# Three row buffers and earlier weight requests in self attention, and a changed order of steps in cross attention

## The chip, the cores and the metric

The kernel runs on one core of one Trainium2 chip. The metric is the time of one execution on the device, in microseconds (us); lower is better.

## What is computed

The reference is one layer on `x` (128 batches x 32 tokens x 256) with a context `ctx` (128 x 257 x 256), all float32. `_layernorm` has no weights.

```python
x = x + xattn(_layernorm(x), ctx, ctx, W_Q, W_K, W_V, W_O)   # 16 heads of 64, softmax over 257 keys
x = x + attn(_layernorm(x), Wq, bq, ..., Wf, bf)             # 16 heads of 16, 32 keys, ALiBi bias
x = x + ffn(_layernorm(x), w_router, w_gate, w_up, w_down)   # 32 experts, top 1, 160 slots each

def ffn(x):
    probs = softmax(xt @ w_router);  top1 = argmax(probs);  gate = probs[top1]
    pos = running count of the tokens with the same expert;  accepted = pos < 160
    buf[expert, pos] = xt            # rows gathered by expert
    y = (silu(buf @ w_gate) * (buf @ w_up)) @ w_down
    return xt + where(accepted, y[slot] * gate, 0)
```

## The kernel before

The program has four blocks, one after another: `prepare`, `cross_attention`, `self_attention` and `experts`. In each, every engine runs a list of its own, written out by hand in order, and the lists meet only at semaphores: TensorE (PE in the profile) multiplies and transposes, VectorE (DVE) and ScalarE (ACT) empty its banks, GpSimd (POOL) works between buffers, and SyncE (SP) asks for nearly all transfers, in the order of its own list. An instruction that waits holds up all that stands behind it on its engine.

`prepare` loads the projections, normalises the first group's tokens, turns (transposes) the last context row of each batch (`c_last`, L116 to L118 and L156 to L159) and the key weights (L165 to L171), and splits float32 operands into a high and a low part, which cross attention multiplies in three passes.

`cross_attention` works through 16 groups of 8 batches. For a batch, GpSimd subtracts the last context row from the other 256 (`subtract`, L356), TensorE turns the result (`turn_c`, L659), ScalarE and VectorE write its two parts (`ct_high`, `ct_low`), TensorE makes four blocks of scores (`scores`, L688), VectorE takes their maxima (`maxs`), ScalarE the exponentials (`exps`), GpSimd scales them (`scale`), TensorE turns them (`turn_p`) and mixes the context (`attend`). `batches` (L468, L584, L750) holds batches 1 to 7 of a group; `between` (L485, L604, L764) ends a group and begins the next one: its queries and its batch 0, then the output product of the old group for its two halves (`out_project`, L742). The next group's tokens are normalised during batch 5, turned by TensorE (`turn_x`, L722), and their two parts `xnt` are written in batch 6 (L472 and L588). The eight matmul banks go round in four rings of two (`order`, L216), and each use of a bank waits until its last use has been emptied.

`self_attention` takes 256 tokens at a time in 16 steps, with the stages of several steps in one round r: TensorE's list for a round is the keys, queries and values of step r + 1, the turn of the probabilities of step r (`turn_prob`, L1390), `count` of step r - 2, `mix` of step r (L1403), the turn of the normalised token rows of step r - 1 (`turn_2`, L1427), the scores of step r + 1, `turn_o`, the router and `out_project`. The value rows go to memory and back in another layout (`spread_v`, L962: a store `v_d` and four loads `v_bd`), and `mix` waits for them. A token row (`row`, L889) holds the normalised token, the sum, the gate and the token number; `norm_2` (L1133) and `sum_z` (L1033) write it, `store_z` stores its middle part, and `scatter` (L1041) sends it to its expert's slot in `buf_d` by an indirect transfer of GpSimd. There are two such rows, so `norm_2` of step i waits for the scatter of step i - 2 (L1136). In each round SP asks for one expert's weights, 768 KB, after the value rows and the store (L994).

`experts` then multiplies the 32 experts' rows, with the weights of the first 16 loaded by then.

Of the kernel before, what the change touches and what calls it, by code (L numbers as in the profile page):

```python
# [20 lines left out]
ALU = mybir.AluOpType  # L21
# [34 lines left out]
def prepare(nc, ins, wq, wq_raw, wkt, wv, wo, wo_raw, cxt, xnt, craw, clast, half, eps, minus, ident, empty, c_in, l_in, late_in):  # L56


    with ExitStack() as ctx:
# [54 lines left out]
        def _(act):  # L114
            nc.scalar.dma_start(x_in[:, :, :], x_rows[0]).then_inc(x_ld, 16)
            nc.scalar.dma_start(cx[:, :], ins["ctx"][:, LM, :]).then_inc(cx_in, 16)  # L116
            act.wait_ge(cx_turned, 1)
            nc.scalar.activation(cxt[:, :, :].rearrange("p c b -> p (c b)"), c_ps[:, 0:KC * NB], ACT.Copy)  # L118
            act.wait_ge(wq_in, 16)
            nc.scalar.activation(wq[:, 0, :], wq_raw[:, 1, :], ACT.Copy, scale=DK ** -0.5).then_inc(wq_hi, 1)  # L120
            act.wait_ge(x_turned, 1)
            nc.scalar.activation(xnt[:, 0], x_ps[:, :], ACT.Copy).then_inc(xnt_hi, 1)
            for n in range(NP // PP):
                act.wait_ge(wk_turned, n + 1)
                nc.scalar.activation(wkt[:, 0, n * PP:(n + 1) * PP, :].rearrange("p a d -> p (a d)"), wk_ps[n][:, :], ACT.Copy).then_inc(wk_hi, 1)

# [26 lines left out]
        @block.tensor  # L153
        def _(pe):
            pe.wait_ge(const_in, 16)
            pe.wait_ge(cx_in, 16)  # L156
            for c in range(KC):
                mm = pe.transpose(c_ps[:, c * NB:(c + 1) * NB], cx[:, c * P:(c + 1) * P], ident[:, :])
            mm.then_inc(cx_turned, 1)  # L159
            pe.wait_ge(xn_done, 1)  # L160
            for c in range(KC):
                for t in range(KC):
                    mm = pe.transpose(x_ps[:, c * GT + t * P:c * GT + (t + 1) * P], x_in[:, t, c * P:(c + 1) * P], ident[:, :])
            mm.then_inc(x_turned, 1)
            pe.wait_ge(wk_in, 16)  # L165
            for n in range(NP // PP):
                for a in range(PP):
                    p = n * PP + a
                    for c in range(KC):
                        mm = pe.transpose(wk_ps[n][:, (a * KC + c) * P:(a * KC + c + 1) * P], wview[:, c, 2 * p:2 * p + 2, :], ident[:, :])  # L170
                mm.then_inc(wk_turned, 1)  # L171


def cross_attention(nc, ins, wq, wq_raw, wkt, wv, wo, wo_raw, cxt, xnt, craw, clast, half, eps, minus, ident, empty, c_in, l_in, late_in, scratch):
# [3 lines left out]
    with ExitStack() as ctx:  # L178
# [128 lines left out]

        @block.sync
        def _(sp):
            def store_x1(g):  # L310
                sp.wait_ge(*emptied(g, ("out", 1)))
                sp.sem_inc(passed_sp, 1)
                sp.dma_start(x1_rows[bass.ds(g, 1)].rearrange("g p c d -> p (g c) d"), xg[:, :, :]).then_inc(x_out, 16)
# [36 lines left out]
            store_x1(G - 1)  # L350
# [4 lines left out]
        def _(pool):  # L355
# [38 lines left out]
            def group(g, last=False):  # L394
                for b in range(GB):
                    if b + 2 < GB:
                        subtract(g, b + 2)
                    elif not last:
                        subtract(g + 1, b + 2 - GB)
                    split_c(g, b)  # L400
                    if b == 0:
                        last_rows(g)
# [18 lines left out]
        def _(act):  # L421
# [102 lines left out]
        def _(dve):  # L524
# [44 lines left out]
            def add_out(g, t):  # L569
                if t == 0:  # L570
                    dve.wait_ge(x_in, (g + 1) * 16)
                dve.wait_ge(*filled(g, ("out", t)))
                dve.tensor_tensor(xg[:, t, :], bank_of(("out", t))[:, 0:D], xg[:, t, :], ALU.add).then_inc(empties["m"], 1)
# [10 lines left out]
            def batches(g):  # L584
                for b in range(1, GB):
                    maxs(g, b, 0)
                    maxs(g, b, 1)
                    if b == LB + 1:  # L588
                        for c in range(KC):
                            low(xnt[:, 1, c, :], xnt[:, 0, c, :], ("xt", c), xt_hi, g * KC + c + 1)  # L590
                    maxs(g, b, 2)
# [12 lines left out]
            def between(g, n):  # L604
# [23 lines left out]
                if g is not None:  # L628
                    add_out(g, 0)
# [7 lines left out]
                if g is not None:  # L637
                    add_out(g, 1)
# [9 lines left out]
        def _(pe):  # L648
# [93 lines left out]
            def out_project(g, t):  # L742
                pe.wait_ge(*emptied(g, ("e", NP - 2)))
                pe.wait_ge(*emptied(g, ("e", NP - 1)))
                pe.wait_ge(*bank_free(g, ("out", t)))
                product(bank_of(("out", t))[:, 0:D],
                        [(heads[:, i, p, t * P:(t + 1) * P], wo[:, j, p * D:(p + 1) * D])
                         for i, j in PASSES for p in range(NP)]).then_inc(fills["m"], 1)
# [15 lines left out]
            def between(g, n):  # L764
# [25 lines left out]
                if g is not None:  # L790
# [4 lines left out]
                    out_project(g, 0)  # L795
# [9 lines left out]
                else:  # L805
                    pe.wait_ge(*emptied(g, ("out", 0)))
                    pe.sem_inc(fills["m"], 1)
                    pe.sem_inc(empties["m"], 1)  # L808
# [3 lines left out]
                if g is not None:  # L812
                    out_project(g, 1)
# [20 lines left out]
def self_attention(nc, ins, scratch, w_expert, we_in, ident, out):  # L834
# [3 lines left out]
    with ExitStack() as ctx:  # L838
# [6 lines left out]
        HV = HD + 1  # L845
# [43 lines left out]
        row = sb("token_row", [P, 2, KC, RW])  # L889
# [34 lines left out]
        z_out = [sem(f"z_out{s}") for s in range(2)]  # L924
# [14 lines left out]
        sent = [sem(f"sent{s}") for s in range(2)]  # L939
# [11 lines left out]
        def _(sp):  # L951
# [24 lines left out]
            def store_z(i):  # L976
                sp.wait_ge(z_ok, i * 2 + 2)
                sp.dma_start(out_rows[i], row[:, i % 2, :, D:2 * D]).then_inc(z_out[i % 2], 16)
# [17 lines left out]
            for s in range(2):  # L996
                sp.wait_ge(z_out[s], G // 2 * 16)

        @block.gpsimd
        def _(pool):  # L1000
# [32 lines left out]
            def sum_z(i):  # L1033
                s = i % 2
                pool.wait_ge(xn2_ok, i + 1)
                if i >= 2:
                    pool.wait_ge(z_out[s], i // 2 * 16)
# [3 lines left out]
            def scatter(i):  # L1041
                s = i % 2
                pool.wait_ge(slot_ok, i + 1)
                pool.wait_ge(z_ok, i * 2 + 2)
                for t in range(KC):
                    pool.indirect_dma_start(out=scratch["buf"], out_offset=bass.IndirectOffsetOnAxis(ap=slot_s[:, s, t:t + 1], axis=0),
# [26 lines left out]
            for s in range(2):  # L1073
                pool.wait_ge(sent[s], G // 2 * 16 * KC)

        @block.scalar
        def _(act):
# [55 lines left out]
            def norm_2(i):  # L1133
                act.wait_ge(shift2_ok, i + 1)
                if i >= 2:
                    act.wait_ge(sent[i % 2], i // 2 * 16 * KC)  # L1136
                    act.wait_ge(xt2_full, i - 1)
                for c in range(KC):
                    op = nc.scalar.activation(row[:, i % 2, c, 0:D], x2[:, c, :], ACT.Identity, scale=rstd2[:, c, :], bias=shift2[:, c, :])
# [57 lines left out]
        def _(dve):  # L1197
# [77 lines left out]
            def give_slots(i):  # L1275
# [15 lines left out]
                dve.reciprocal(row[:, s, :, GATE:TOK], esum[:, s])  # L1291
# [37 lines left out]
        def _(pe):  # L1329
# [97 lines left out]
            def turn_2(i):  # L1427
# [3 lines left out]
                turn(xt2_b, row[:, i % 2, :, 0:D]).then_inc(xt2_full, 1)  # L1431
# [367 lines left out]
```

## Time and profile before

| | |
|---|---|
| median of 3 runs | 1829.06 us (1823.3 to 1839.34) |
| the profiled execution | 1829.99 us |
| its span, from the first to the last instruction | 1828.2 us |
| TensorE busy in the span | 1707.2 us, 93% |
| VectorE, ScalarE, GpSimd busy | 1106.6, 1059.6, 764.5 us |
| granted TensorE clock, mean | 0.977 of full speed |
| mean rate of all transfers | 82 GB/s |

The times in the views are us from the start of the span. "Busy" of TensorE counts the time in which a matmul is in its pipeline; "idle before" names what ended the idle time just before an instruction.

### The profile page before, as it was taken

The page shows a single profiled execution, that of the slowest core. Times are in us where ns is not written, and L with a number is a line of the kernel's source. Part 1 is how long each engine was busy: PE and PEld are TensorE (multiplying, and loading weights), DVE is VectorE, ACT ScalarE, POOL GpSimd, SP SyncE. Part 2 cuts the span into 40 slices and gives each one's busy share as a digit, 9 for nine tenths or more (in the row PEclk, how much of TensorE's full clock was granted, in tenths as well). Part 3 has the DMA queues.
Part 4 walks back from the last instruction along what each step waited for, and adds up shares of the span by engine and source line. Part 5 has one row for each costly group of instructions (what it writes and reads, how often), then busy time and mean ns, then how long its engine had stood idle before and what let it go on. Part 6 is the DMA issues. An engine that isn't in the chain of part 4 may idle for free. (4 is left out here: it accounts for less than half of the span.)

```text
span 1828.2 us, 43724 instructions
## 1 busy us (share of the span) xinstructions
PE 1707.2 (93%) x14346; PEld 1496.3 (82%) x14346; DVE 1106.6 (61%) x2457; ACT 1059.6 (58%) x2675; POOL 764.5 (42%) x787
## 2 busy tenths in 40 slices
PE   6999999999999999999999999999996989885897
PEld 5888888888989888888888888988884877774787
DVE  5666666666675666666666666665663777673222
ACT  4656566666666665656666666666562666552221
POOL 3625253443526161625243342525251555553233
PEclk9999999999999999999999999999998999996899
DMA  4313122121213030213122121313022555553592
GB/s 151 81 33 79 31 70 52 49 59 42 69 32 81 26 84 26 78 36 74 45 57 58 43 64 38 70 32 83 23 53 64 143 165 166 170 164 104 189 329 79
DMA packets 110173, 150.54 MB, mean 82 GB/s; under 512 B 27912, under 2 KB 75788, under 8 KB 109648
## 3 DMA queue, kind: packets, MB, share of 16 engines
q1 hardware_dynamic: 103568, 135.97, 26.7%
q0 software_dynamic: 4480, 12.14, 1.7%
q10 hardware_dynamic: 1984, 0.92, 0.2%
q8 instruction: 43, 0.70, 0.2%
q14 instruction: 98, 0.80, 0.2%
HBM read 113.49 MB, written 37.04 MB: 82 GB/s over the span
## 5 line engine op out<-in xcount | busy, mean ns | idle before, releaser
L368 POOL TENSOR_TENSOR cs<-craw,cs 128x512 fp32r<-128x512 f32 x128 | 165.6, 1294 | 670.8 <-ACT cs L451 670.8
L656 PE MATMUL s_bank<-ct,qu 128*128 128x258 f32 x3072 | 430.8, 289 | 1.7 <-ACT prob L462 1.4
L656 PEld LDWEIGHTS s_bank<-ct,qu 128*128 128x128 f32 x3072 | 385.3, 189 | 25.9 <-issue 20.0
L462 ACT ACTIVATE prob<-s_bank,negmax 128x257 f32<-128x257 f32 x512 | 242.9, 477 | 257.8 <-DVE negmax L554 255.1
L656 PE MATMUL u_bank<-pt,cs 128*128 128x512 f32 x1536 | 379.5, 395 | 0.3 <-ACT pt L426 0.3
L656 PEld LDWEIGHTS u_bank<-pt,cs 128*128 128x128 f32 x1536 | 280.1, 188 | 58.9 <-ACT pt L426 0.5
L554 DVE TENSOR_REDUCE negmax<-s_bank 128x1 f32<-128x257 f32 x512 | 210.7, 421 | 190.6 <-PE s_bank L656 190.5
L373 POOL TENSOR_TENSOR prob<-prob,rinv 128x1024 f32<-128x1024 f32 x112 | 212.1, 1894 | 116.3 <-DVE rinv L558 115.9
L531 DVE TENSOR_TENSOR pt<-pt_bank,pt 128x512 fp32r<-128x512 f32 x256 | 173.3, 682 | 3.0 <-ACT pt L426 2.9
L361 POOL TENSOR_TENSOR craw<-craw,clast 128x512 f32<-128x512 f32 x128 | 164.4, 1285 | 0.0
L550 DVE TENSOR_SCALAR u<-u_bank,c_last_group 128x512 f32<-128x512 f32 x128 | 96.0, 750 | 104.2 <-ACT u L445 104.1
L445 ACT ACTIVATE u<-u_bank,c_last_group 128x512 f32<-128x512 f32 x128 | 88.2, 689 | 108.7 <-PE u_bank L656 108.7
L426 ACT ACTIVATE pt<-pt_bank 128x512 fp32r<-128x512 f32 x256 | 139.0, 601 | 11.3 <-PE pt_bank L704 11.3
L704 PE MATMUL pt_bank<-identity,prob 128*128 128x128 f32 x1024 | 133.5, 273 | 10.5 <-DVE prob L563 9.5
L704 PEld LDWEIGHTS pt_bank<-identity,prob 128*128 128x128 f32 x1024 | 114.8, 141 | 14.6 <-issue 14.2
L738 PE MATMUL pt_bank<-u,w_v 128*64 128x256 f32 x1024 | 124.6, 385 | 1.5 <-DVE u L550 1.2
L531 DVE TENSOR_TENSOR ct<-m_bank,ct 128x512 fp32r<-128x512 f32 x128 | 88.4, 691 | 51.6 <-ACT ct L426 51.6
L656 PE MATMUL m_bank<-x_norm_t,w_q 128*128 128x256 f32 x768 | 108.5, 292 | 0.1
L531 DVE TENSOR_TENSOR qu<-s_bank,qu 128x512 fp32r<-128x512 f32 x128 | 82.5, 686 | 38.2 <-ACT qu L426 38.1
L462 ACT ACTIVATION_READ_ACCUMULATOR prob<-s_bank,negmax 128x1 f32 x512 | 101.0, 197 | 4.5 <-issue 4.4
L656 PEld LDWEIGHTS m_bank<-x_norm_t,w_q 128*128 128x128 f32 x768 | 98.6, 194 | 6.1 <-DVE ct L531 0.4
L656 PE MATMUL m_bank<-w_o,heads 128*128 128x256 f32 x768 | 98.7, 285 | 2.0 <-PEq L808 1.0
(170 smaller groups left out, 2662.1 us busy)
## 6 DMA issues: line engine op xcount, KB each, us to landing
craw<-in_ctx SPq DMA_DIRECT2D x128, 256.0 KB, 2.6
w_expert<-in_w_ffn SPq DMA_DIRECT2D x32, 768.0 KB, 7.5
clast<-in_ctx SPq DMA_DIRECT2D x128, 128.0 KB, 3.1
buf_d<-empty_rows SPq DMA_DIRECT2D x16, 642.5 KB, 5.8
rows<-buf_d SPq DMA_DIRECT2D x32, 257.0 KB, 3.6
v_d<-v_sb SPq DMA_DIRECT2D x16, 272.0 KB, 2.3
v_bd<-v_d SPq DMA_DIRECT2D x64, 68.0 KB
x_next<-in_x SPq DMA_DIRECT2D x16, 256.0 KB, 2.6
```

Of the source, the lines that this page charges most:

```text
L361: pool.tensor_tensor(craw[:, b % CS, :, :], craw[:, b % CS, :, :], clast[:, b % 2, :].unsqueeze(1).broadcast_to([P, KC, D]), ALU.subtract) ...
L368: pool.tensor_tensor(cs[:, s, 1, :, :], craw[:, b % CS, :, :], fp(cs[:, s, 0, :, :]), ALU.subtract).then_inc(c_split, 1)
L373: pool.tensor_tensor(prob[:, b % 2, :, 0:LM], prob[:, b % 2, :, 0:LM], rinv[:, b % 2, :].unsqueeze(2).broadcast_to([P, RT, LM]), ALU.mult) ...
L426: nc.scalar.activation(out, held(what, out), ACT.Copy).then_inc(done, 1)
L445: nc.scalar.activation(u_rows(b, 0), bank_of(("u", b, 0))[:, :], ACT.Identity, bias=clg[:, 0, b:b + 1]).then_inc(u_act, 1)
L462: nc.scalar.activation(prob[:, b % 2, r, :], bank_of(("s", b, r))[:, 0:LK], ACT.Exp, bias=negmax[:, b % 2, r:r + 1], accum_out=rowsum[:, b ...
L531: dve.tensor_tensor(out, held(what, out), fp(hi), ALU.subtract).then_inc(empties_of(what), 1)
L550: dve.tensor_scalar(u_rows(b, 1), bank_of(("u", b, 1))[:, :], clg[:, 1, b:b + 1], None, ALU.add).then_inc(empties["u"], 1)
L554: dve.tensor_reduce(negmax[:, b % 2, r:r + 1], bank_of(("s", b, r))[:, 0:LK], AX.X, ALU.max, negate=True).then_inc(s_max, 1)
L656: mm = pe.matmul(out, w, m, start=first and i == 0, stop=last and i == len(terms) - 1)
L704: mm = pe.transpose(out[:, r * P:(r + 1) * P], prob[:, b % 2, r, c * P:(c + 1) * P], ident[:, :])
L738: mm = pe.matmul(bank_of(("e", p))[s * DK:(s + 1) * DK, 0:GT], wv[:, c * H * DK + h * DK:c * H * DK + (h + 1) * DK], u[:, c, :, h, :], sta ...
```

## The change

In `self_attention` there are RB = 3 rows instead of two, each with semaphores of its own for its scatter and its store; `norm_2` and `sum_z` wait for what used the row three steps ago. The slot numbers keep two buffers, and `give_slots` keeps its wait for the scatter two steps back. SP asks for the expert weights of a round when both halves of `p_t` are copied, ahead of the value rows and the store.

```diff
-        row = sb("token_row", [P, 2, KC, RW])
+        row = sb("token_row", [P, RB, KC, RW])
...
                     load_xb(r + 1)
+                if 0 <= r < NW:
+                    sp.wait_ge(pt_ok, (r + 1) * KC)
+                    load_experts(nc.sync, ins, w_expert, we_in, r)
+                if 0 <= r + 1 < G:
                     spread_v(r + 1)
                 if 0 <= r - 1 < G:
                     store_z(r - 1)
-                if 0 <= r < NW:
-                    load_experts(nc.sync, ins, w_expert, we_in, r)
...
             def norm_2(i):
                 act.wait_ge(shift2_ok, i + 1)
-                if i >= 2:
-                    act.wait_ge(sent[i % 2], i // 2 * 16 * KC)
-                    act.wait_ge(xt2_full, i - 1)
+                if i >= RB:
+                    act.wait_ge(sent[i % RB], i // RB * 16 * KC)
+                    act.wait_ge(xt2_full, i - RB + 1)
...
                 if i >= 2:
-                    dve.wait_ge(sent[s], i // 2 * 16 * KC)
+                    dve.wait_ge(sent[(i - 2) % RB], ((i - 2) // RB + 1) * 16 * KC)
```

In `cross_attention` the two parts of the next group's tokens are written ahead of the first two maxima and exponentials of batch 6. On GpSimd, batch 0 of a group runs the split, the last rows and the scaling first and then the subtraction for batch 2, which stood ahead of them. The last group's second output product takes the bank place of a context that isn't there, so it needs no wait for the first one.

```diff
                 for b in range(1, GB):
-                    exps(g, b, 0)
-                    exps(g, b, 1)
                     if b == LB + 1:
                         for c in range(KC):
                             high(g, xnt[:, 0, c, :], ("xt", c), xt_hi)
+                    exps(g, b, 0)
+                    exps(g, b, 1)
...
                 for b in range(GB):
+                    if b == 0:
+                        split_c(g, b)
+                        last_rows(g)
+                        scale(g, b)
+                        subtract(g, b + 2)
+                        continue
...
+        def second_out(g, n):
+
+            return (g, ("out", 1)) if n is not None else (g + 1, ("ct", 1))
```

VectorE's `low` and `maxs` are exchanged in the same way as ScalarE's `high` and `exps`. In `prepare`, the turn and the copy of `c_last` go behind those of the key weights, and GpSimd's subtractions for the first two batches, which opened `cross_attention`, now stand at the end of `prepare`:

```diff
+            for b in range(2):
+                pool.wait_ge(l_in[b], 16)
+                pool.wait_ge(c_in[b], 16)
+                pool.tensor_tensor(craw[:, b], craw[:, b], clast[:, b, :].unsqueeze(1).broadcast_to([P, KC, D]), ALU.subtract)
...
-            subtract(0, 0)
-            subtract(0, 1)
+
+            pool.sem_inc(c_less, 2)
```

## Rows read from the trace of the kernel before

**Rows 1.** View of stretches: cross attention; busy us by engine, clock, DMA share, GB/s
```profile
16.51:1396.84 1380.33, 1344.95 (x10304) 1179.66 (x10304) 883.31 (x1856) 867.39 (x2240) 565.40 (x451) 1.00 0.20 53
```

**Rows 2.** Waits of TensorE: who ended them, us in total, times, longest
```profile
PE bank L1333 <- ACT token_row L1139: 33.0, 14, 7.2
PE m_bank L665 <- DVE x_norm_t L531: 15.7, 16, 1.1
...
PE m_bank L656 <- PEq L808: 1.0, 1, 1.0
```

**Rows 3.** View of stretches: twelve rounds of self attention, two rows and the sum
```profile
1449.15:1462.97 13.82, 13.60 (x200) 11.91 (x198) 12.62 (x33) 9.60 (x23) 9.29 (x16) 1.00 0.65 196
...
1511.27:1525.06 13.79, 13.59 (x199) 11.91 (x198) 10.48 (x32) 9.71 (x23) 8.44 (x15) 1.00 0.61 175
...
sum 189.97, PE 168.71 PEld 147.26 DVE 138.66 ACT 116.19 POOL 110.02; mean PE 14.06 PEld 12.27 DVE 11.55 ACT 9.68 POOL 9.17
```

**Rows 4.** Timeline, last rounds of self attention: start, us, engine, instruction, idle before
```profile
1646.31 0.66 PE L1333 MATMUL bank<-identity,token_row 128*128 128x128 f32 x4 [2.22 <-ACT token_row L1139]
...
1663.03 1.12 PE L1333 MATMUL bank<-identity,token_row 128*128 128x128 f32 x4 [7.20 <-ACT token_row L1139]
...
1666.56 3.76 PE L1424 MATMUL bank<-w_f,o_t 128*128 128x256 f32 x8
...
1661.88 1.09 ACT L1139 ACTIVATE token_row<-x_tile,shift,rstd 128x256 f32<-128x256 f32 x2 [7.44 <-issue]
...
1655.77 0.19 POOL L1021 TENSOR_TENSOR shift<-mean_var,rstd 128x2 f32<-128x2 f32 x1
```

**Rows 5.** Timeline, the round from 1511.27 and the next: PE, ACT, SP
```profile
1528.88 1.16 PE L1412 MATMUL bank<-v_bd,p_t 128*32 128x68 f32 x64
...
1512.34 1.09 ACT L1125 ACTIVATE p_t<-bank 128x512 f32<-128x512 f32 x2
...
1519.31 1.81 SPq L974 DMA_DIRECT2D v_bd<-v_d  x4
```

**Rows 6.** Line L1499, the weight loads of self attention (15)
```profile
DMA to landing us min/median/max: 5.0/7.1/8.6
```

**Rows 7.** Transfers issued in self attention: count, size of one, median us to landing
```profile
v_d<-v_sb SPq DMA_DIRECT2D x15, 272.0 KB, 2.2
```

**Rows 8.** Timeline, batch 6 of a group: PE, DVE, ACT
```profile
82.43 0.66 PE L665 MATMUL m_bank<-identity,craw 128*128 128x128 f32 x4 [0.98 <-DVE x_norm_t L531]
82.85 1.69 PE L656 MATMUL s_bank<-ct,qu 128*128 128x258 f32 x12
...
81.95 0.76 DVE L531 TENSOR_TENSOR x_norm_t<-m_bank,x_norm_t 128x256 fp32r<-128x256 f32 x2 [0.91 <-ACT x_norm_t L426]
...
80.73 0.19 ACT L462 ACTIVATION_READ_ACCUMULATOR prob<-s_bank,negmax 128x1 f32 x1
```

**Rows 9.** Timeline, batch 1 of a group: POOL, PE's weight loads
```profile
129.56 1.28 POOL L361 TENSOR_TENSOR craw<-craw,clast 128x512 f32<-128x512 f32 x1
...
130.76 0.47 PEld L665 LDWEIGHTS m_bank<-identity,craw 128*128 128x128 f32 x4
```

**Rows 10.** Timeline, `prepare` and the first matmul of cross attention
```profile
3.69 0.43 SPq L96 DMA_DIRECT2D craw<-in_ctx  x1
...
13.77 2.47 DVE L150 TENSOR_TENSOR w_kt<-turn,w_kt 128x512 fp32r<-128x512 f32 x4
...
17.97 1.11 PE L665 MATMUL m_bank<-identity,craw 128*128 128x128 f32 x4 [4.69 <-POOL craw L361]
```

**Rows 11.** Line L96, the first two context loads
```profile
DMA to landing us min/median/max: 10.0/10.1/10.3
```

**Rows 12.** Timeline, slot numbers in two rounds, and the sum of the row
```profile
1453.53 1.18 DVE L1297 TENSOR_TENSOR slot_s<-slot_f,refused 128x2 int32<-128x2 f32 x1
...
1529.44 0.16 DVE L1297 TENSOR_TENSOR slot_s<-slot_f,refused 128x2 int32<-128x2 f32 x1
...
1453.51 1.18 POOL L1039 TENSOR_TENSOR token_row<-x_tile,token_row 128x512 f32<-128x512 f32 x1
```

More of the change, by code:

```diff
@@ L155, in _ @@
             pe.wait_ge(const_in, 16)
[L156 to L159, printed above, removed]
             pe.wait_ge(xn_done, 1)
@@ L171, in _ @@
                 mm.then_inc(wk_turned, 1)
+            pe.wait_ge(cx_in, 16)
+            for c in range(KC):
+                mm = pe.transpose(c_ps[:, c * NB:(c + 1) * NB], cx[:, c * P:(c + 1) * P], ident[:, :])
+            mm.then_inc(cx_turned, 1)
 def cross_attention(nc, ins, wq, wq_raw, wkt, wv, wo, wo_raw, cxt, xnt, craw, clast, half, eps, minus, ident, empty, c_in, l_in, late_in, scratch):
@@ L306, in turned_before, with store_x1 @@
             return (g - 1, ("ct", GB + b - CS)) if b < CS else (g, ("ct", b - CS))
+        def second_out(g, n):
+            return (g, ("out", 1)) if n is not None else (g + 1, ("ct", 1))
         @block.sync
         def _(sp):
-            def store_x1(g):
-                sp.wait_ge(*emptied(g, ("out", 1)))
+            def store_x1(g, n=True):
+                sp.wait_ge(*emptied(*second_out(g, n)))
                 sp.sem_inc(passed_sp, 1)
@@ L567, in e_low, with add_out @@
                 low(heads[:, 1, p, :], heads[:, 0, p, :], ("e", p), e_hi, g * NP + p + 1)
-            def add_out(g, t):
+            def add_out(g, t, at):
                 if t == 0:
                     dve.wait_ge(x_in, (g + 1) * 16)
-                dve.wait_ge(*filled(g, ("out", t)))
-                dve.tensor_tensor(xg[:, t, :], bank_of(("out", t))[:, 0:D], xg[:, t, :], ALU.add).then_inc(empties["m"], 1)
+                dve.wait_ge(*filled(*at))
+                dve.tensor_tensor(xg[:, t, :], bank_of(at[1])[:, 0:D], xg[:, t, :], ALU.add).then_inc(empties["m"], 1)
             def stats_next(g):
@@ L628, in between @@
                 if g is not None:
-                    add_out(g, 0)
+                    add_out(g, 0, (g, ("out", 0)))
                 if n is not None:
@@ L740, in head_values, with out_project @@
                 mm.then_inc(fills["pt"], 1)
-            def out_project(g, t):
+            def out_project(g, t, to):
                 pe.wait_ge(*emptied(g, ("e", NP - 2)))
                 pe.wait_ge(*emptied(g, ("e", NP - 1)))
-                pe.wait_ge(*bank_free(g, ("out", t)))
-                product(bank_of(("out", t))[:, 0:D],
+                pe.wait_ge(*bank_free(*to))
+                product(bank_of(to[1])[:, 0:D],
                         [(heads[:, i, p, t * P:(t + 1) * P], wo[:, j, p * D:(p + 1) * D])
@@ L794, in between @@
                         pe.sem_inc(empties["m"], 1 + NP)
-                    out_project(g, 0)
+                    out_project(g, 0, (g, ("out", 0)))
                 else:
@@ L804, in between @@
                     turn_c(n, 1)
[L805 to L808, printed above, removed]
                 if n is not None:
@@ L923, in self_attention @@
         v_in = [sem(f"v_in{s}") for s in range(2)]
-        z_out = [sem(f"z_out{s}") for s in range(2)]
+        z_out = [sem(f"z_out{s}") for s in range(RB)]
         aggr_ok, var_ok, rstd_ok, shift_ok, xn_ok = (sem(f"ln1_{n}") for n in ("aggr", "var", "rstd", "shift", "xn"))
@@ L938, in self_attention @@
             sem(n) for n in ("n_full", "place_ok", "taken_ok", "own_place", "late", "slot_ok"))
-        sent = [sem(f"sent{s}") for s in range(2)]
+        sent = [sem(f"sent{s}") for s in range(RB)]
         block = ctx.enter_context(nc.Block())
@@ L977, in store_z @@
                 sp.wait_ge(z_ok, i * 2 + 2)
-                sp.dma_start(out_rows[i], row[:, i % 2, :, D:2 * D]).then_inc(z_out[i % 2], 16)
+                sp.dma_start(out_rows[i], row[:, i % RB, :, D:2 * D]).then_inc(z_out[i % RB], 16)
             load_x1(0)
@@ L993, in _ @@
                     store_z(r - 1)
-                if 0 <= r < NW:
-                    load_experts(nc.sync, ins, w_expert, we_in, r)
-            for s in range(2):
-                sp.wait_ge(z_out[s], G // 2 * 16)
+            for s in range(RB):
+                sp.wait_ge(z_out[s], len(range(s, G, RB)) * 16)
         @block.gpsimd
@@ L1041, in scatter @@
             def scatter(i):
-                s = i % 2
+                s = i % RB
                 pool.wait_ge(slot_ok, i + 1)
@@ L1072, in _ @@
                     rstd_2(r)
-            for s in range(2):
-                pool.wait_ge(sent[s], G // 2 * 16 * KC)
+            for s in range(RB):
+                pool.wait_ge(sent[s], len(range(s, G, RB)) * 16 * KC)
         @block.scalar
@@ L1430, in turn_2 @@
                     pe.wait_ge(pt_ok, (i + 2) * KC)
-                turn(xt2_b, row[:, i % 2, :, 0:D]).then_inc(xt2_full, 1)
+                turn(xt2_b, row[:, i % RB, :, 0:D]).then_inc(xt2_full, 1)
             def router(i):
```

30 lines of the change are left out of this document (14 added, 16 removed).

## The prediction

> **What bounds the kernel now.** I read the view of stages first. In cross attention, 1380 of the 1828 us, TensorE is busy for 1344.95 us, 97% [rows 1]: whatever is to shorten this stage must take away one of TensorE's own waits, and a step put on another engine costs nothing so long as TensorE doesn't wait for it. So the second view is the list of TensorE's waits by what ended them, longest first [rows 2]. Three of its rows are touched by the diff: 33.0 us in 14 waits for the token rows that ScalarE normalises in self attention (L1139); 15.7 us in 16 waits, one for each group of cross attention, for the next group's normalised tokens; and one of 1.0 us for a bank before the last output product.
>
> The third view cuts self attention into rounds, from one transposition of probabilities (L1400) to the next. Twelve rounds take 189.97 us; the first of them, which has no wait for a token row, takes 13.82 us, with TensorE busy for 13.60 us at full clock [rows 3]. So the rounds have a floor near 13.8 us and stand at 15.8 on average. What keeps them there is the buffer: `norm_2` of round r writes row buffer r % 2 and waits until the scatter of two steps ago has left it. The chain of waits that ended last lies in the expert stage, which the diff leaves as it is: that stage is moved, not shortened.
>
> **The change part by part.** The sum is made against the profiled execution, 1829.99 us (span 1828.2), which is 0.9 us above the median of the three runs, 1829.06.
>
> *Three row buffers.* `norm_2`, the sum and the store now ask for a scatter or store that is one step older, about 13.8 us. The longest wait of the old form is 7.44 us [rows 4], so the older scatter is done by then, and what is left is TensorE's own 13.82 us per round: 12 x 13.82 = 165.84 against 189.97, a gain of 24.1. The next round loses its 2.22 us wait: 2.2. In the round after that ScalarE started `norm_2` at 1661.88, 7.44 us late; the next thing it needs is GpSimd's shift, finished at 1655.77 + 0.19 = 1655.96 [rows 4]. That is 5.9 us. From the transposition at 1663.03 to the end of the output product at 1666.56 + 3.76 = 1670.32 TensorE then ran at half its clock (1.12 us for a transposition that took 0.66 before, a granted clock of 0.5 of full speed), after it had stood idle for 7.20 us. With a wait of about 1.3 us in its place (the wait of 2.22 us was followed by full-speed work, 0.66) the 7.29 us shrink by between 0 and 3.6 us; ScalarE's copies in between don't shrink, so I take 2.5. Together 34.7. `give_slots` on VectorE keeps its wait for the scatter two steps back, since the slot numbers still have two buffers; it runs in the round after `norm_2` of the same tokens, so it had this wait already satisfied and still has.
>
> *Expert weights in mid-round.* SP (the sync engine's queue) asks for 768 KB once `p_t` is copied, and only then writes `v_d` and reads `v_bd`. Behind the new wait on SP stand those v parts, the store and the next x loads; TensorE waits for the v parts in `mix` of the next round. Take T as the start of a round. `p_t` is copied at T + 2.2 (1512.34 + 1.09 against 1511.27, the start of one of the rounds [rows 3]); the reads of `v_bd` began at T + 8.0 and take 1.81 us to issue; the next `mix` starts 3.8 us into the next round (1528.88 against 1525.06), so at T + 17.6 [rows 5]. If the weights are served wholly before the v parts, and take the longest landing of the old order, 8.6 us [rows 6], they are done at T + 10.8; `v_d` takes another 2.2 [rows 7], the four issues 1.81, and their landing, which no row gives, I set at the same 2.2: T + 17.0. That is hidden by 0.6 us even so; at the median of 7.1 by 2.1 us, and without any queueing by some 5 us. So it costs nothing, under the cover of nearly a whole round, and what it would cost without that cover is a rival below. The Trainium skill ("DMA: Bandwidth & Descriptors", Queues, rings and completion order) says that an SDMA engine takes the descriptors of one ring in order; by it the serial reckoning just made is the right one, and it also comes out hidden.
>
> *Next tokens' two parts ahead.* In batch 6 of a group ScalarE and VectorE now write `xnt` before the first two maxima and exponentials, not after. TensorE's wait of 0.98 us before the turn of a context (one in each group, 15.7 us in all) goes. What is late next: the maxima come 0.76 us later, as VectorE's two subtractions take that long, so the exponential that empties the first score bank ends at 80.73 + 0.19 + 0.76 = 81.68 instead of 80.92. The scores that want this bank started at 82.85 and now could at 82.85 - 0.98 = 81.87 [rows 8]. It is free by then, with 0.2 us to spare. From 0 (the whole gain given back) to 15.7 I take 14.9, which leaves 0.05 us a group for the narrow margin.
>
> *GpSimd's subtraction for batch 2 moved behind the scaling.* It was done before the group began and is now the last thing before TensorE wants it. The subtraction that now stands behind the scaling (that of batch 3) ran from 129.56 to 130.84, and TensorE's load for the turn of batch 2 began at 130.76 [rows 9]. With the signal I take 0.13 us a group, 2.1 us in all; the bounds are nothing and a whole subtraction, 1.28 us a group, 20. The subtraction of batch 3 moves by 1.28 us too, but TensorE asks for it only one batch later. SP's loads for batch 4 wait for the moved subtraction and so are asked for later; they are used by a subtraction behind the scaling of batch 1, and I cost them at nothing, under the cover of the whole of batch 1.
>
> *Start and end of cross attention.* The last-context transposition goes behind the key weights and GpSimd's first two subtractions move into `prepare`. Before, TensorE opened the stage at 17.97, after 4.69 us of waiting for a subtraction, though `prepare` ended at 13.77 + 2.47 = 16.24. The second context lands at 3.69 + 10.1 = 13.8 [rows 10, 11], so the two subtractions end near 15.1 (1.28 each), and the stage can open there. The gain lies between one subtraction, 1.3, and 17.97 - 15.1 = 2.9; I take 2.1. The last group's second output product gets a bank of its own: 1.0 [rows 2].
>
> Sum: 34.7 + 14.9 - 2.1 + 2.1 + 1.0 = 50.6. 1829.99 - 50.6 = 1779.4; I forecast 1779 us.
>
> **The rivals.**
>
> *VectorE becomes the bound of the rounds.* In the round without a wait, VectorE's slot numbers took 1.18 us beside GpSimd's sum of the row, which ran at the same moment and took 1.18 us; in another round they took 0.16 [rows 12]. Behind them VectorE scales the attention output `o_sb`, which TensorE turns next; TensorE lost 0.22 us in that round, 13.82 less 13.60 [rows 3]. With the third buffer this sum comes early in every round, so this meeting becomes the rule. One more operation held up by about 1 us a round would make TensorE's wait 0.9 us longer: 11 rounds x 0.9 = 10, so 1789 us. For it: 12.62 of that round's 13.82 us are VectorE's [rows 3]. Against it: the round I reckon with has one such meeting in it already. The Trainium skill ("SBUF — State Buffer", SBUF: two separate sides) states it as a rule: GpSimd and VectorE share a port pair, held for the whole of an instruction. The rows agree in size (1.18 beside 1.18); by that rule the sum stays as it is with the one meeting that the 13.82 holds, and is 1789 with a second.
>
> *The wait for `xnt` turns into one for a score bank.* If the late maxima cost as much as was saved, 14.9 goes: 1794 us. For it: a margin of 0.2 us. Against: the order of the rows above.
>
> *The rounds keep their length.* If `norm_2` only waits for something else (the shift, or VectorE behind `give_slots`), the 34.7 goes: 1814 us, within 1%. Against: the first of the twelve rounds, where all these stood and nothing waited.
>
> *The v parts come late, and it is slower.* Place: `mix`, which waits for `v_bd`. The point at which it begins to cost: weights that land more than 9.2 us after they are asked for (8.6 + 0.6). From there each microsecond costs one in each of 14 rounds; at 12.8 us the whole gain is gone, and at 14.2 us, twice the old median, it costs 5.0 x 14 = 70 us: 1849 us. For it: 768 KB stand in front of the v parts on one queue. Against: the longest landing seen was 8.6, with the x loads right behind.
>
> **How the numbers follow.** Forecast 62%, VectorE's bound 14%, the score bank 11%, rounds unchanged 9%, late v parts 4%. The forecast with every unknown at its best (2.9 at the start, 3.6 for the clock, no late subtraction, rounds at 13.60, which is 2.6 less) is 1772; with some play for the spread of the runs the range begins at 1768. Upward it takes in the two smaller rivals, to 1794, and the start and clock terms at their worst: 1800. What lies beyond (13%) is left out. A measurement of this kernel can tell about 1% from no change, 18 us. Faster by over 1% (below 1811) are the first three, 87%; within 1% the fourth, 9%; slower the last, 4%.
>
> **What would show it.** Right: TensorE's row for the token rows falls from 33.0 to about 4 (the last step still waits for the shift), the rounds stand at 13.6 to 14.0, the row for `xnt` is gone with no row of like size for a score bank or a context, self attention from its first load to its last scatter is about 35 us shorter, and the expert stage is as long as it was. Wrong: a row of TensorE for `v_bd` or `o_sb`, rounds over 14.5 us, waits of more than 0.3 us a group for a context from GpSimd's subtraction, or a slow clock between rounds where nothing waits.

## The result, and the profile after

The changed kernel takes 1763.66 us (median of 4 runs, 1762.77 to 1764.49) against 1827.86 us for the kernel before beside it: a ratio of 0.964, 95% interval 0.9595 to 0.9685. The profiled executions stand at 1762.77 against 1829.99 us, spans of 1761.0 and 1828.2: 67.2 us less, where the sum gave 50.6. The direction was right, the time lies below the range's lower end of 1768 us.

Where the 67.2 us went is told by two marks in the timeline of each kernel: the first load of `x_tile` by SP, with which self attention begins, and TensorE's first turn of gathered rows, with which the experts begin. First the kernel before:

```profile
1399.51 0.38 SPq L955 DMA_DIRECT2D x_tile<-x_d  x1
...
1694.42 0.70 PE L1658 MATMUL ebank<-identity,rows 128*128 128x128 f32 x2 [12.18 <-DMA rows<-buf_d]
```

The same two in the changed kernel:

```profile
1368.56 0.38 SPq L963 DMA_DIRECT2D x_tile<-x_d  x1
...
1628.27 0.71 PE L1668 MATMUL ebank<-identity,rows 128*128 128x128 f32 x2 [12.50 <-DMA rows<-buf_d]
```

Up to the first mark 30.95 us are gained, where the steps of the sum made 14.9 - 2.1 + 2.1 + 1.0 = 15.9. Between the marks the stage goes from 294.91 to 259.71 us: 35.2, forecast 34.7. The experts take 132.73 instead of 133.78. So nearly the whole miss, 15.05 of 16.6 us, lies in cross attention.

The list of TensorE's waits in the changed kernel (who ended them, us in total, times, longest), for [rows 2]:

```profile
PE bank L1343 <- ACT token_row L1149: 5.1, 2, 3.4
PE m_bank L677 <- POOL ct L420: 3.0, 1, 3.0
...
PE bank L1343 <- DVE o_sb L1245: 1.1, 6, 0.2
```

The row for `x_norm_t` is gone, that for the token rows has fallen from 33.0 to 5.1 us, the one ended by PEq is gone. Nothing of like size has come in their place: `o_sb`, the rival's operand, is 1.1 us in all.

One more row is gone, and that is the point of this case. In the kernel before it stood in the same list, fifth from the top:

```profile
PE pt_bank L704 <- DVE prob L563: 9.5, 15, 0.6
```

Once in each group but the last TensorE waited 0.6 us for VectorE's scaling of batch 7, the one batch in eight that VectorE scales. The diff doesn't touch this scaling, and I passed the row over. Its timeline in the kernel before, beside GpSimd:

```profile
92.79 2.23 DVE L563 TENSOR_SCALAR prob<-prob,rinv 128x256 f32<-128x256 f32 x4
...
92.80 1.29 POOL L361 TENSOR_TENSOR craw<-craw,clast 128x512 f32<-128x512 f32 x1
```

The instruction that runs at the same moment on GpSimd is the subtraction for batch 2 of the next group: the one that the change moves. In the changed kernel GpSimd is idle there, and the four scalings take half as long:

```profile
90.87 1.14 DVE L575 TENSOR_SCALAR prob<-prob,rinv 128x256 f32<-128x256 f32 x4
```

The rest of the profile answers to the rows of before as follows. The stage of cross attention, for [rows 1], by the view of stretches (length, busy us by engine, clock, DMA share, GB/s); TensorE is now busy for 99.4% of it (1341.89 of 1350.19 us):

```profile
15.71:1365.90 1350.19, 1341.89 (x10304) 1181.15 (x10304) 861.85 (x1856) 864.21 (x2240) 563.51 (x449) 1.00 0.21 55
```

Twelve rounds of self attention by the same view, two of them and the sum, for [rows 3]:

```profile
1418.13:1431.95 13.82, 13.59 (x199) 11.91 (x198) 12.62 (x33) 9.59 (x23) 9.28 (x16) 1.00 0.69 200
1431.95:1445.51 13.56, 13.56 (x199) 11.91 (x198) 12.03 (x33) 9.71 (x23) 9.09 (x16) 1.00 0.61 188
...
sum 164.11, PE 162.97 PEld 142.84 DVE 147.59 ACT 115.87 POOL 109.78; mean PE 13.58 PEld 11.90 DVE 12.30 ACT 9.66 POOL 9.15
```

The rounds alternate between 13.8 and 13.6 us (VectorE busy for 12.6 us in the longer, 12.0 in the shorter). VectorE's timeline in the two rounds shown:

```profile
1421.31 1.10 DVE L1304 TENSOR_SCALAR refused<-pos 128x2 f32<-128x2 f32 x1
...
1422.51 1.18 DVE L1307 TENSOR_TENSOR slot_s<-slot_f,refused 128x2 int32<-128x2 f32 x1
...
1435.08 0.88 DVE L1304 TENSOR_SCALAR refused<-pos 128x2 f32<-128x2 f32 x1
...
1436.06 1.19 DVE L1307 TENSOR_TENSOR slot_s<-slot_f,refused 128x2 int32<-128x2 f32 x1
```

The meeting of [rows 12], slot numbers beside GpSimd's sum of the row, stands in each of the twelve rounds (1.18 to 1.19 us). Ahead of it stands a second one: `refused` beside GpSimd's `x_plus_bias`, 1.10 us here in the longer round and 0.88 in the shorter, against 0.17 in the last rounds. TensorE waits 0.2 us for `o_sb` in the longer rounds alone.

Batch 6 of the first group, timeline of PE, DVE and ACT, for [rows 8]: the parts come first, and neither the turn of the context nor the scores behind it wait.

```profile
78.23 0.66 ACT L438 ACTIVATE x_norm_t<-m_bank 128x256 fp32r<-128x256 f32 x2
79.12 0.74 DVE L543 TENSOR_TENSOR x_norm_t<-m_bank,x_norm_t 128x256 fp32r<-128x256 f32 x2
79.78 0.74 DVE L566 TENSOR_REDUCE negmax<-s_bank 128x1 f32<-128x257 f32 x2
...
80.57 0.60 PE L677 MATMUL m_bank<-identity,craw 128*128 128x128 f32 x4
80.93 1.70 PE L668 MATMUL s_bank<-ct,qu 128*128 128x258 f32 x12
```

The last rounds of self attention on TensorE, for [rows 4], and the first matmul of cross attention, for [rows 10]:

```profile
16.60 1.09 PE L677 MATMUL m_bank<-identity,craw 128*128 128x128 f32 x4 [3.01 <-POOL ct L420]
...
1597.97 0.66 PE L1343 MATMUL bank<-identity,token_row 128*128 128x128 f32 x4 [1.70 <-ACT token_row L1149]
...
1600.23 3.63 PE L1434 MATMUL bank<-w_f,o_t 128*128 128x256 f32 x8
...
1608.37 1.11 PE L1343 MATMUL bank<-identity,token_row 128*128 128x128 f32 x4 [3.45 <-ACT token_row L1149]
```

The transfers of self attention (KB each, median us to landing), for [rows 6, 7]: the weights land after 4.5 instead of 7.1 us, the v parts after 4.2 instead of 2.2.

```profile
w_expert<-in_w_ffn SPq DMA_DIRECT2D x16, 768.0 KB, 4.5
...
v_d<-v_sb SPq DMA_DIRECT2D x15, 272.0 KB, 4.2
...
buf_d<-token_row,slot_s POOLq DMA_INDIRECT x27, 4.7
```

### The profile page after: what moved, and what is told of

Same layout as the page of the kernel before. It is cut to its first block and busy times, and to the rows that moved or that the text cites. A ratio compares the mean times of both kernels' runs of the same rounds, so it can differ in the third digit from the quotient of the medians.

```text
span 1761.0 us, 43721 instructions
## 1 busy us (share of the span) xinstructions
PE 1695.0 (96%) x14346; PEld 1490.0 (85%) x14346; DVE 1095.0 (62%) x2457; ACT 1056.0 (60%) x2675; POOL 765.0 (43%) x787
## 5 line engine op out<-in xcount | busy, mean ns | idle before, releaser
L750 PEld LDWEIGHTS pt_bank<-u,w_v 128*64 128x64 f32 x1024 | 68.1, 136 | 38.9 <-DVE heads L543 2.3
```

The source lines that it names most:

```text
L750: mm = pe.matmul(bank_of(("e", p))[s * DK:(s + 1) * DK, 0:GT], wv[:, c * H * DK + h * DK:c * H * DK + (h + 1) * DK], u[:, c, :, h, :], sta ...
```

## The experiments

Two questions were open. Does the extra gain in cross attention come from GpSimd's order (theory A) or from the place of the two parts? And which of the two parts of the change to self attention carries its gain (theory C: the third buffer)? The table has one line for each kernel, from its profiled execution. "Group" is the mean time from one group's scaling of batch 7 to the next: the last start less the first, over 15, from the row of that line (1374.1 and 92.8 in the kernel before).

| kernel | group | start of self attention | from there to the experts | experts | median (before beside it) |
|---|---|---|---|---|---|
| before | 85.42 | 1399.51 | 294.91 | 133.78 | |
| changed | 83.57 | 1368.56 | 259.71 | 132.73 | 1763.66 (1827.86) |
| new GpSimd order alone | 84.79 | 1390.56 | 294.17 | 133.27 | 1819.21 (1826.86) |
| parts first alone | 84.23 | 1380.77 | 295.25 | 133.48 | 1809.40 (1826.86) |
| third buffer alone | | 1400.10 | 259.52 | 136.88 | 1795.56 (1826.86) |
| early weights alone | | 1400.14 | 267.22 | 136.24 | 1800.33 (1826.86) |
| both, self attention only | | 1399.61 | 260.71 | 133.78 | 1794.61 (1830.78) |
| changed, old GpSimd order | 84.25 | 1378.12 | 259.41 | 137.47 | 1774.45 (1830.78) |
| changed, spare subtraction | 84.34 | 1379.26 | 260.12 | 133.22 | 1775.29 (1830.78) |
| changed, early behind scaling | 83.47 | 1365.96 | 259.99 | 133.35 | 1761.11 (1830.78) |

**GpSimd's new order alone**, in the kernel before:

```diff
 for b in range(GB):
+    if b == 0:
+        split_c(g, b)
+        last_rows(g)
+        scale(g, b)
+        subtract(g, b + 2)
+        continue
     if b + 2 < GB:
         subtract(g, b + 2)
```

> The kernel before with one edit: in a group's batch 0, GpSimd's subtraction for batch 2 stands behind its three other operations there. Theory A (the missing 16 us of cross attention are VectorE's scaling of batch 7, 2.23 us for four instructions beside that subtraction in the kernel before and 1.14 us in the changed one): 1.05 us for each of 15 groups less, so 1810 to 1815 us beside 1827.9; the scaling's four instructions take about 1.14 us together and TensorE's wait for them (9.5 us over 15) is gone. Theory B (the gain comes from the next tokens' parts standing first, and the order on GpSimd is worth nothing or costs the 2.1 us that I forecast): 1826 to 1831 us, and TensorE's wait for the scaling may go, but comes up elsewhere at the same length.

Measured: 1819.21 against 1826.86 us, ratio 0.996 (0.9944 to 0.9977). TensorE's wait for the scaling is gone, and so are the long scalings; their row (ns minimum, median, maximum, first and last start):

```profile
L569 DVE TENSOR_SCALAR prob<-prob,rinv x64: 346/350/354, 93.2 to 1365.0; 128x256 f32<-128x256 f32 x64
```

In the kernel before the same row runs up to 1446 ns with the median where it was:

```profile
L563 DVE TENSOR_SCALAR prob<-prob,rinv x64: 341/343/1446, 92.8 to 1374.1; 128x256 f32<-128x256 f32 x64
```

So only one of the four was slow in each of 15 groups, the first (1.45 us in the first group), by 1.1 us. Theory A has the mechanism, and its price was twice too high: of the 1.09 us that VectorE saves, TensorE had waited for only 0.63, so self attention starts 8.95 us sooner, not 15.

**The two parts first, alone**, in the kernel before:

```diff
-                    exps(g, b, 0)
-                    exps(g, b, 1)
                     if b == LB + 1:
                         for c in range(KC):
                             high(g, xnt[:, 0, c, :], ("xt", c), xt_hi)
+                    exps(g, b, 0)
+                    exps(g, b, 1)
```

and the same on VectorE with `maxs` and `low`.

> The kernel before with one edit: the two parts of the next tokens' transpose stand ahead of batch 6's maxima and exponentials on ScalarE and VectorE. Theory A (this edit is worth the wait that it takes away, 15.7 us over 16 groups, and the rest of cross attention's gain is GpSimd's order): 1811 to 1815 us, VectorE's scaling of batch 7 still 2.23 us for four. Theory B (this edit alone carries all of cross attention's 30 us): 1796 to 1800 us.

Measured: 1809.40 against 1826.86 us, ratio 0.99 (0.9881 to 0.9919). The wait for `x_norm_t` is gone, and the wait for the scaling stays at 9.7 us. Self attention starts 18.74 us sooner: between the two theories, nearer to A. The group is 1.19 us shorter, where the wait taken away was 0.98. With the order alone (8.95) that makes 27.7 of the 30.95 us; 3.26 are left for the start and the last bank.

**The third row buffer alone**, in the kernel before: `RB = 3` for the row buffer and its semaphores as in the diff, with the weights still asked for at the end of a round.

> The kernel before with the third row buffer in self attention alone; the expert weights are asked for at the end of a round as before. Theory C (the third buffer carries self attention's gain, as forecast: nobody waits any more for a scatter's landing): 1791 to 1796 us, rounds of 13.6 to 13.8 us, TensorE's wait for token_row under 8 us. Theory D (part of the gain hangs on the transfers, which land sooner where the weights are asked for mid-round: weights 7.1 to 4.5 us, scatters 7.0 to 4.7): 1800 to 1822 us, with a wait for a transfer left in the rounds.

**The weights in mid-round alone**, in the kernel before:

```diff
                     load_xb(r + 1)
+                if 0 <= r < NW:
+                    sp.wait_ge(pt_ok, (r + 1) * KC)
+                    load_experts(nc.sync, ins, w_expert, we_in, r)
+                if 0 <= r + 1 < G:
                     spread_v(r + 1)
                 if 0 <= r - 1 < G:
                     store_z(r - 1)
-                if 0 <= r < NW:
-                    load_experts(nc.sync, ins, w_expert, we_in, r)
```

> The kernel before with two row buffers and the expert weights asked for mid-round, behind the wait for the probability transpose. Theory C (that place is worth nothing by itself): 1825 to 1830 us, rounds still 15.7 to 15.9 us. Theory D (scatters that land 2.3 us sooner shorten the wait for token_row, 2.36 us a round, by up to that much in 12 rounds): 1800 to 1815 us, token_row's wait down from 33.0 us to 5 to 20.

Measured: the third buffer alone 1795.56 against 1826.86 us, ratio 0.9825 (0.9809 to 0.9842); the early weights alone 1800.33, ratio 0.9848 (0.9827 to 0.9868). From the start of self attention to the experts, 35.4 us are gained by the one and 27.7 by the other, though both together gain only 35.2. With the third buffer alone the twelve rounds reach the floor, with the weights as late as ever:

```profile
sum 164.21, PE 163.10 PEld 142.97 DVE 147.96 ACT 115.92 POOL 109.92; mean PE 13.59 PEld 11.91 DVE 12.33 ACT 9.66 POOL 9.16
```

With the early weights alone TensorE's wait for the token rows falls from 33.0 to 10.4 us:

```profile
PE bank L1335 <- ACT token_row L1141: 10.4, 5, 3.9
```

The scatters land after 4.2 us there, against 6.9 in the kernel before (medians of the stretch from 1400 to 1690 in both), and `norm_2` waits for just that landing. So theory C holds for the third buffer, and D for the early weights by themselves: both edits remove the same wait, one by waiting for an older scatter, the other by letting the scatter land sooner.

**Both, with the old cross attention**, to see whether the early weights add anything:

> The kernel before with both parts of the change to self attention (third row buffer, weights asked for mid-round) and the old cross attention. Theory C (the third buffer makes the early weights worth nothing more): 1794 to 1797 us, as with the third buffer alone (1795.6). Theory D (the early weights give some 3 to 5 us on top, outside the rounds, as the changed kernel's time behind cross attention is 36.3 us shorter against 32.3 with the third buffer alone): 1790 to 1793 us.

Measured: 1794.61 against 1830.78 us, ratio 0.9803 (0.9785 to 0.9822). The stage takes 260.71 us, no less than with the third buffer alone (259.52). The 3 us by which the kernels differ lie in the experts, 133.78 against 136.88, whose code is the same. A second execution of the third buffer alone asked whether they belong to the late weights:

> The kernel before with the third row buffer alone, a second time. Whether the early weights add anything behind the rounds: if the expert stage's 136.9 us of the first run belong to the weights asked for late, it is 136 to 138 again, and the median 1794 to 1798; if they belong to the execution, it can be 133 and the median like that with both parts (1794.6, ratio 0.980).

Measured: 1796.54 against 1827.82 us, ratio 0.9824 (0.9804 to 0.9844), with 261.19 us for the stage and 135.73 for the experts. That is between the two values. Neither the times (the intervals overlap) nor the stage show a gain from the early weights on top; one of 2 or 3 us would not be seen in these runs.

**The old GpSimd order put back into the changed kernel**, from the other side:

> The changed kernel with GpSimd's old order put back in batch 0 of a group, nothing else. Theory A (the edits of cross attention add up: that order alone, undone from the other side, is worth 0.60 us a group as in the run that made it alone): 9 us slower than the changed kernel, so 1771 to 1775 us, VectorE's scaling of batch 7 again 2.2 us for four, TensorE's wait for it again 9 to 10 us in 15. Theory B (the order only matters beside the old place of the two parts): 1762 to 1766 us.

Measured: 1774.45 us, ratio 0.9696 (0.9678 to 0.9714). The wait for the scaling is back, 9.7 us in 15, and self attention starts 9.56 us later than in the changed kernel. The order is worth about the same with the parts first (9.56 us) and last (8.95); theory B falls.

**A spare subtraction at the old place**, in the changed kernel: one more subtraction for each group, of the same form, on tiles that nothing else uses.

```diff
+            def spare_subtract(g):
+                pool.wait_ge(pad_set, g + 3)
+                pool.tensor_tensor(spare[:, :, :], spare[:, :, :], spare_last[:, :].unsqueeze(1).broadcast_to([P, KC, D]), ALU.subtract).then_inc(pad_set, 1)
...
                     if b == 0:
+                        spare_subtract(g)
                         split_c(g, b)
```

> The changed kernel with one more subtraction on GpSimd in each group, of the same form but on spare tiles that nothing else reads or writes, at the place where the subtraction for batch 2 stood in the kernel before. Theory A (the scaling is slow because two engines work at the same moment, whatever the data): the scaling of batch 7 takes 2.2 us for four again, TensorE waits about 0.6 us for it, and the time is 1772 to 1778 us (0.78 us x 15 = 11.7 for the scaling, and up to 2 for GpSimd's own 1.28 us in front of its other work). Theory B (the old order was slow because of what the subtraction reads, writes or signals): scaling 1.14 us, 1763 to 1766 us.

Measured: 1775.29 us, ratio 0.9703 (0.9682 to 0.9724). The timeline at the first group's end:

```profile
90.03 2.24 DVE L583 TENSOR_SCALAR prob<-prob,rinv 128x256 f32<-128x256 f32 x4
...
90.02 1.31 POOL L405 TENSOR_TENSOR spare<-spare,spare_last 128x512 f32<-128x512 f32 x1
...
92.40 1.09 PE L724 MATMUL pt_bank<-identity,prob 128*128 128x128 f32 x8 [0.65 <-DVE prob L583]
```

The data have nothing to do with it: the scaling is as slow as in the kernel before, TensorE waits as long, and the group is 0.77 us longer than in the changed kernel. It is the two engines at one moment.

**Early, but behind the scaling**, in the changed kernel: `subtract(g + 1, 2)` at the end of a group, behind a wait for VectorE's last scaling, so that neither the collision nor the late turn is left.

```diff
+                if not last:
+                    pool.wait_ge(p_scaled, (g + 1) * GB)
+                    pool.sem_inc(passed, 1)
+                    subtract(g + 1, 2)
```

The subtraction for batch 2 in batch 0 goes, and the one of the first group moves ahead of the loop.

> The changed kernel with GpSimd's subtraction for batch 2 back ahead of the group, but behind a wait for VectorE's scaling of batch 7. Theory A (early is good and only the overlap with the scaling was bad): the scaling stays at 1.14 us for four, the turns of batches 1 and 2 lose the 0.09 and 0.07 us by which they came later in the run with the new order alone, so 0.16 us x 15 = 2.4 us less: 1760 to 1763 us. Theory B (any early place costs as much as it saves, as VectorE's next operations are held up in the scaling's place): 1764 to 1774 us.

Measured: 1761.11 us, ratio 0.9629 (0.9607 to 0.965); self attention starts 2.60 us sooner than in the changed kernel. The place, in its timeline:

```profile
89.69 1.14 DVE L576 TENSOR_SCALAR prob<-prob,rinv 128x256 f32<-128x256 f32 x4
91.45 0.75 DVE L563 TENSOR_SCALAR u<-u_bank,c_last_group 128x512 f32<-128x512 f32 x1 [0.62 <-ACT u L458]
92.12 0.68 DVE L544 TENSOR_TENSOR ct<-m_bank,ct 128x512 fp32r<-128x512 f32 x1
...
91.18 1.28 POOL L369 TENSOR_TENSOR craw<-craw,clast 128x512 f32<-128x512 f32 x1 [1.45 <-DVE prob L576]
```

Because its interval overlaps that of the changed kernel, both ran once more on one chip:

> The changed kernel as it is, on the chip on which the next run is timed. From its first times: 1762 to 1766 us. Its expert stage, from the first turn of gathered rows to the end, took 132.7 us in the first profile; eight others with the same code there took 133 to 137.5. If that spread belongs to the execution and not to the edits, it is between 132 and 138 here too, whichever value comes.

> The version with GpSimd's subtraction for batch 2 early but behind VectorE's scaling, timed beside the changed kernel on one chip. Theory A (early is good, only the overlap was bad): 2.4 us less, by 0.15 us a group, a ratio lower by 0.0013; self attention starts 2.6 us sooner than in the changed kernel, as in its first profile. Theory B (no gain): the same medians within 1 us and the same start of self attention.

Measured: 1763.68 us for the changed kernel (ratio 0.9648, 0.9632 to 0.9665) and 1761.97 for the new version (0.9637, 0.962 to 0.9654). The times alone don't tell them apart. The start of self attention does, twice: 1368.56 and 1367.98 us in the changed kernel, 1365.96 and 1365.81 in the new one, 2.60 and 2.17 us sooner. Not all of this is the edit's: of these, 1.08 and 0.21 us lay already ahead of TensorE's second turn of a context (37.34 and 36.33 against 36.26 and 36.12 us), where the subtraction for batch 2 isn't wanted yet. Left are 1.5 and 2.0 us, where 2.4 was reckoned, and the group is 0.10 us shorter in both pairs, where 0.16 was. In the second pair the experts took 135.64 us in the changed kernel and 138.25 in the new version, which hides as much. So a gain in cross attention is shown, a gain in the whole time isn't.

## Why the prediction was wrong, and where it was right

**The step that failed** is "GpSimd's subtraction for batch 2 moved behind the scaling". I put it as a loss of 2.1 us, with bounds of nothing and 20 us of loss, and no gain. Alone it is a gain of 8.95 us: 11.05 of the 15.05 us missed in cross attention. The half that I did reckon, 0.13 us a group for the late turns, was about right: the version with the early place gets back 0.10 us a group. What I left out is what the instruction had been doing where it stood. I asked what it would be late for at its new place, and not what ran beside it at the old one, though TensorE's wait for the scaling, 9.5 us in 15, stood in the list that I read, and [rows 12] had shown what such a meeting does: 1.18 us beside 1.18 us, against 0.16. I used that row for a rival in self attention alone.

The Trainium skill ("SBUF — State Buffer", SBUF: two separate sides), which I had cited beside that rival, states the general form: the port pair that GpSimd and VectorE share goes whole to one instruction, and the other engine is blocked until it ends, if VectorE's instruction has two inputs in SBUF or runs in a mode that uses both ports. The trace agrees in size: the first scaling takes 1.446 us beside a subtraction of 1.29, and about 0.34 without it; no run here shows the mode in which the scaling runs. The price doesn't follow from the 1.1 us that VectorE loses in each of 15 groups, 16 us in all, as the first experiment expected. It was the 9.5 us for which TensorE waited.

**A term that was too small** is the parts ahead, 14.9 us: alone it gains 18.74. I had bounded it by the wait, 15.7 us. But a group got 1.19 us shorter for a wait of 0.98; likewise the order alone gained 0.63 net for a wait of 0.63, though it also made the turns later. The row of a wait counts the idle time of TensorE's matmuls, and its weight loads wait longer. In the kernel before, the same release has a row of theirs:

```profile
PEld m_bank L665 <- DVE x_norm_t L531: 18.2, 15, 1.2
```

That is 1.2 us each, as much as the group lost, and 18.2 in all, near the 18.74. That the loads set the difference is argued from this fit, not tried by itself. The rival that this wait turns into one for a score bank fell: there is no such row.

**Self attention** came out as forecast, 35.2 against 34.7, with terms that miss in opposite directions, so that the close fit of the sum is in part luck. The rounds gave 189.97 - 164.11 = 25.9 (24.1), since every second one is 13.56 us long. The wait of 7.20 us fell to 1.70, 5.5 (5.9). The clock gave less: from the turn to the end of the output product 5.89 us (1600.23 + 3.63 - 1597.97) instead of 7.29, so 1.4 (2.5); the turn took 0.66 us instead of 1.12 at a granted clock of 1.00, but the product behind it still 3.63 (3.76) at 0.52 to 0.54, near the lower of the two levels (1.2 GHz), though TensorE had stood idle for only 1.70 us. The last turn waits 3.45 instead of 2.54 us, -0.9, which I had not counted. With the wait of 2.22 us that went as forecast these make 34.1; the other 1.1 lie behind the last full round and are not assigned. The rival by which VectorE becomes the bound did not come true: `o_sb` costs 0.2 us in every second round. Its premise did, as the meeting is now in every round; but I had misread the round of 13.82 us, which holds not one such meeting but two (`refused` took 1.10 us in it, at 1452.33, beside the 1.18 of the slot numbers), so the floor had both in it.

**The early weights** cost nothing that these runs show, and the v parts are not late: the changed kernel has no wait of TensorE for `v_bd`. The serial reckoning was too dark: the weights land after 4.5 us, not 8.6. That they need no term in the sum is right only beside the third buffer. Without it the edit is worth 27.7 us, and I had no term for that, as I took the scatters' landing as given.

**Start and end of cross attention**, 3.1 forecast, have 3.26 left over for them after the two edits measured alone. The first matmul is 1.37 us earlier (17.97 less 16.60), near the lower bound: GpSimd's two subtractions end at 15.41, not far from the 15.1 reckoned, but TensorE opens the stage only 1.19 us later. The wait of 1.0 us is gone. The remaining 0.9 us is not assigned, and it is little above what the start of self attention varies between kernels with the same cross attention (1399.51 to 1400.14 us).

## What to carry to other kernels

Before an instruction is moved on GpSimd, look at what VectorE does at the moment from which it goes and at the one to which it comes: a bound on a move needs both, and it needs a gain as well as a loss. Two edits that remove the same wait are not a sum; take each with the other already in place. The time of a wait in the list is a first estimate of what its removal gives, not a bound: here 15.7 us of waiting gave 18.74, and 9.5 us gave 8.95, as the move made other steps late.

## What was not expected of the hardware

Only the first of VectorE's four scalings was held up beside GpSimd's subtraction, for 1.1 us. It ended 0.15 us after that instruction (92.79 + 1.446 against 92.80 + 1.29), and `refused` and the slot numbers end within 0.03 us of theirs; this looks like waiting until GpSimd's instruction is done rather than running slower beside it. Two of VectorE's operations that read a matmul bank were not held: in the version with the early place, `u` (0.75 us) and `ct` (0.68 us) run while GpSimd subtracts from 91.18 to 92.46, and take what they take in the changed kernel at the same place with GpSimd idle (0.75 and 0.68). Whether the bank is the reason was not tried.

A transfer of 768 KB asked for 2.2 us into a round landed after 4.5 us, against 7.1 at the round's end, and the loads and scatters that had stood beside it became faster too: `x_tile` 7.8 to 4.5 us, the scatters 7.0 to 4.7 (medians of the stretches from 1420 to 1660 and from 1390 to 1600). Only the v parts, now right behind it, became slower. It is the place of the weights that does it: with the early weights alone they land after 4.4 us, with the third buffer alone after 6.5.

The experts' stage, with the same code in all kernels, took between 132.7 and 138.3 us in the profiled executions, and 132.73 and 135.64 in two of the same kernel. In the longest TensorE waited 18.1 us for the gathered rows and was busy for 122.71 at a granted clock of 0.93; in the shortest it waited 14.9 and was busy for 120.48 at 0.95. Why was not tried; a difference of some 3 us in the whole time says nothing here unless the stage in which it lies is named.
